# Attention sums turned in blocks on VectorE, and two tiles' moments on ScalarE

### What is the reference?

```python
msg = h_neigh[None, :, :] + E[edge_types]
q = (h_target @ Wq.T + bq).reshape(Bt, H, DH)
k = (msg @ Wk.T + bk).reshape(Bt, Bn, H, DH)
v = (msg @ Wv.T + bv).reshape(Bt, Bn, H, DH)
scores = jnp.einsum('bhd,bnhd->bhn', q, k) / np.sqrt(DH)
mask = adjacency[:, None, :] == 0
attn = jax.nn.softmax(jnp.where(mask, -1e9, scores), axis=-1)
attn = jnp.where(mask, 0.0, attn)
out = jnp.einsum('bhn,bnhd->bhd', attn, v).reshape(Bt, d)
x = layernorm(x + out @ Wo.T + bo)      # eps 1e-5, no scale or shift
```

### Which lines change?

- VectorE turns the sums in blocks of 32x32 (`nc.vector.transpose`), with no transpose on TensorE either way: each head's strip of 32 partitions then holds target rows, and the features and the denominator lie along the free axis. The first four macro tiles are turned at once from SBUF into PSUM, macro tile 4 from SBUF into SBUF, and 5, 6 and 7 straight from the sums in PSUM.
- The sums are divided and turned back in groups of 4, 2 and 2 macro tiles. The projection of a tile takes two matmuls, one for each four heads, with Wo laid out in strips; Wo is loaded by a transfer of its own.
- The small number that guards the denominator enters by a matmul of one row ahead of the sums of macro tiles 5, 6 and 7, which before had it in the copy.
- ScalarE makes the moments of tiles 0 and 1 (a pass for the mean, a pass for the squares); VectorE makes those of tiles 2 and 3 as before.
- Masking: head 2 of macro tile 5 goes from GpSimd (which also keeps 3 and 1) to VectorE, head 0 of macro tile 7 from VectorE to TensorE. Several sums, scores and outputs get other banks, and the stores leave as tile 2, tile 3, tiles 0 and 1.

The diff, cut to its core (removed helpers stand in the kernel above):

```diff
-PARTS = [range(0, 2), range(2, 3), range(3, 4)]
+GROUPS = [range(0, 4), range(4, 6), range(6, 8)]
+COPIED = 5
+BY_ACT = range(0, 2)
 HEADS = [2, 3, 0, 1]
-POOL_HEADS = [[3, 1], [3, 0], [2, 3], [2, 3], [2, 3], [2, 3, 1], [2, 3], [2]]
-DVE_HEADS = [[], [1], [1], [1], [1], [], [0, 1], [0]]
+POOL_HEADS = [[3, 1], [3, 0], [2, 3], [2, 3], [2, 3], [3, 1], [2, 3], [2]]
+DVE_HEADS = [[], [1], [1], [1], [1], [2], [0, 1], []]
...
         def score_bank(m, g):
-            return [ps_u[0], ps_u[3], ps_s[2], ps_u[1]][g] if m == LASTM else ps_s[g]
+            return [ps_s[2], ps_u[3], ps_u[0], ps_u[1]][g] if m == LASTM else ps_s[g]
         def peaks_place(m):
-            return {0: ps_s[0], 1: slot(2), LASTM: slot(LASTM)}[m][:, 0:P]
+            return {0: ps_s[0], 1: slot(2), LASTM: score_bank(LASTM, 2)}[m][:, 0:P]
         def sum_of(m):
-            return (slot(m + 3) if m < 4 else [bank_of(LASTM, 1), ps_s[3], ps_s[0], ps_s[1]][m - 4])[:, 0:P]
-        turn_bank = [slot(LASTM), ps_u[0], ps_u[3]]
-        back_bank = [slot(LASTM), slot(LASTM), ps_s[3]]
-        out_bank = [ps_u[1], ps_s[0], ps_s[2]]
-        def part_of(i):
-            return max(i - 1, 0)
+            return (slot(m + 3) if m < 4 else [ps_u[3], ps_s[3], ps_s[0], ps_s[1]][m - 4])[:, 0:P]
+        turned = [slot(LASTM)[:].rearrange("p (m b j) -> p m b j", m=4, b=QUAD), o_turn[:, 4:6], o_turn[:, 6:8]]
+        inverse = [r_denom[:, 0:4, :], ps_s[3][:, 0:2 * QUAD].rearrange("p (m b) -> p m b", m=2), r_denom[:, 6:8, :]]
         def out_of(i):
-            return out_bank[part_of(i)][:, tile(i - PARTS[part_of(i)].start)]
+            return [slot(LASTM), ps_s[3], ps_s[2], ps_u[3]][i][:, 0:D]
...
+            sp.dma_start(vin_sb[:, D:3 * D], vin[:, D:3 * D]).then_inc(wo_in, 16)
...
-            for tiles, ready in zip(PARTS, y_ready):
-                sp.wait_ge(ready, len(tiles))
+            for tiles in (range(2, 3), range(3, 4), range(0, 2)):
+                for i in tiles:
+                    sp.wait_ge(y_ready[i], 1)
                 sp.dma_start(out_v[:, tiles.start:tiles.stop, :],
                              y_sb[:, tiles.start:tiles.stop, :]).then_inc(y_out, 16)
...
+            nc.gpsimd.memset(guard_row[:].rearrange("p (g j) -> p g j", g=QUAD)[:, :, 0:DH], 0.0).then_inc(guard_row_ready, 1)
+            nc.gpsimd.memset(guard_row[:].rearrange("p (g j) -> p g j", g=QUAD)[:, :, DH:STRIP], TINY
+                             ).then_inc(guard_row_ready, 1)
+            nc.gpsimd.memset(one_row[:], 1.0).then_inc(guard_row_ready, 1)
+            nc.gpsimd.memset(o_norm[:, :, :, DH:STRIP], 0.0).then_inc(pads_ready, 1)
...
-            act.dma_start(vin_sb[:], vin).then_inc(vin_in, 16)
+            act.dma_start(vin_sb[:, 0:D], vin[:, 0:D]).then_inc(vin_in, 16)
...
+            def moments(n):
+                i = BY_ACT[n]
+                act.wait_ge(projected[i], 1)
+                if n:
+                    act.wait_ge(squared, n)
+                nc.scalar.activation(centred[:], out_of(i), ACT.Identity, scale=-1.0 / D,
+                                     accum_out=less_mean[:, n, :]).then_inc(mean_taken, 1)
+                act.wait_ge(mean_taken, n + 1)
+                nc.scalar.activation(centred[:], out_of(i), ACT.Square, bias=less_mean[:, n, :],
+                                     accum_out=square_sum[:, n, :]).then_inc(squared, 1)
+            def deviation(i):
+                act.wait_ge(aggregated, i - BY_ACT.stop + 1)
+                nc.scalar.activation(std[:, i:i + 1, :], mean_var[:, i:i + 1, 1:2], ACT.Sqrt,
                                      bias=eps[:]).then_inc(std_ready, 1)
-            deviation(0)
-            copy_o(LASTM)
-            act.wait_ge(rstd_ready, 1)
+            moments(0)
+            moments(1)
+            act.wait_ge(squared, 2)
+            nc.scalar.activation(std[:, 0:2, :], square_sum[:], ACT.Sqrt, bias=eps[:], scale=1.0 / D).then_inc(std_ready, 1)
+            deviation(2)
+            deviation(3)
             act.wait_ge(off_ready, 1)
-            for i in PARTS[0]:
+            for i in BY_ACT:
                 nc.scalar.activation(y_sb[:, i, :], out_of(i), ACT.Identity, bias=mean_off[:, i, :],
-                                     scale=rstd[:, i, :]).then_inc(y_ready[0], 1)
-            copy_back(1)
-            copy_back(2)
-            deviation(1)
-            deviation(2)
+                                     scale=rstd[:, i, :]).then_inc(y_ready[i], 1)
...
+            def turn_copied(m0, m1, to):
+                for m in range(m0, m1):
+                    dve.wait_ge(o_copied[m], 1)
+                nc.vector.transpose(to.rearrange("p m b j -> p (m b j)"),
+                                    o_sb[:, m0:m1, :].rearrange("p m b -> p (m b)")).then_inc(o_turned, 1)
+            def turn_summed(m):
+                dve.wait_ge(summed, m + 1)
+                nc.vector.transpose(o_turn[:, m, :, :].rearrange("p b j -> p (b j)"), sum_of(m)).then_inc(o_turned, 1)
+            def invert(group):
+                dve.wait_ge(o_turned, [1, 3, 5][group])
+                nc.vector.reciprocal(inverse[group], turned[group][:, :, :, DH]).then_inc(inverted, 1)
+            def normalise(group):
+                ms = GROUPS[group]
+                dve.wait_ge(inverted, group + 1)
+                dve.wait_ge(pads_ready, 1)
+                out_ = o_norm[:, ms.start:ms.stop, :, 0:DH].rearrange("p m b j -> p (m b) j")
+                nc.vector.tensor_tensor(out_, turned[group][:, :, :, 0:DH].rearrange("p m b j -> p (m b) j"),
+                                        inverse[group].rearrange("p m (b o) -> p (m b) o", o=1)
+                                                      .broadcast_to(list(out_.shape)),
                                         ALU.mult).then_inc(o_ready, 1)
...
+            def turn_back(group):
+                ms = slice(GROUPS[group].start, GROUPS[group].stop)
+                dve.wait_ge(o_ready, group + 1)
+                nc.vector.transpose(o_back[:, ms, :].rearrange("p m b -> p (m b)"),
+                                    o_norm[:, ms, :, :].rearrange("p m b j -> p (m b j)")).then_inc(back_ready, 1)
+            def moments(i):
+                dve.wait_ge(projected[i], 1)
+                nc.vector.bn_stats(stats[:, i, :], out_of(i)).then_inc(stats_ready, 1)
+                dve.wait_ge(stats_ready, i - BY_ACT.stop + 1)
+                nc.vector.bn_aggr(mean_var[:, i, :], stats[:, i, :]).then_inc(aggregated, 1)
...
-            for p in range(3, MACROS):
+            for p in range(3, LASTM):
                 unit_max(p, range(QUAD))
-                if p == LASTM:
-                    normalise(0)
-                    add_peaks(LASTM)
                 for g in DVE_HEADS[p - 2]:
                     mask_probs(p - 2, g)
+            unit_max(LASTM, [0, 1])
+            for g in DVE_HEADS[LASTM - 2]:
+                mask_probs(LASTM - 2, g)
+            unit_max(LASTM, [2, 3])
+            dve.wait_ge(unit_maxed[0], MACROS)
+            turn_copied(0, 4, turned[0])
+            invert(0)
+            add_peaks(LASTM)
+            normalise(0)
+            turn_copied(4, 5, o_turn[:, 4:5])
             for g in DVE_HEADS[LASTM - 1]:
                 mask_probs(LASTM - 1, g)
-            copy_o(5)
-            copy_back(0)
-            for g in DVE_HEADS[LASTM]:
-                mask_probs(LASTM, g)
-            copy_o(6)
-            moments(0)
-            invert_deviation(0)
+            turn_back(0)
+            turn_summed(5)
+            invert(1)
+            normalise(1)
+            turn_back(1)
+            turn_summed(6)
+            turn_summed(LASTM)
+            invert(2)
+            normalise(2)
+            turn_back(2)
+            moments(2)
+            moments(3)
+            invert_deviation(slice(0, 2), 1)
             dve.wait_ge(rstd_ready, 1)
-            nc.vector.scalar_tensor_tensor(mean_off[:], mean_var[:, 0:2, 0:1], -1.0, rstd[:, 0:2, :], ALU.mult,
-                                           ALU.mult).then_inc(off_ready, 1)
-            normalise(1)
-            normalise(2)
-            moments(1)
-            moments(2)
-            invert_deviation(1)
-            finish(2)
-            invert_deviation(2)
-            finish(3)
+            nc.vector.tensor_tensor(mean_off[:], less_mean[:], rstd[:, 0:2, :], ALU.mult).then_inc(off_ready, 1)
+            invert_deviation(slice(2, 3), 2)
+            finish(2, 2)
+            invert_deviation(slice(3, 4), 3)
+            finish(3, 3)
...
             def bank_free(m, g):
                 if m == LASTM:
-                    if g == 2:
+                    if g == 0:
                         exp_done(m - 1, 2)
                     else:
                         for u in range(QUAD):
                             pe.wait_ge(unit_maxed[u], MACROS)
                         if g == 1:
                             pe.wait_ge(o_copied[4], 1)
+                        elif g == 2:
```

(140 more changed lines are left out.)

### What does the profiler show before the change?

How to read it: one execution, slowest core, us unless ns; L and a number is a source line. 1 busy time by engine, 2 the same in 40 slices (tenths; PEclk the granted TensorE clock), 3 DMA queues, 4 the chain that set the end, 5 groups by cost and what they waited for, 6 DMA issues and landing times.

```text
span 48.7 us, 1777 instructions
## 1 busy us (share of the span) xinstructions
PE 43.7 (90%) x684; PEld 32.7 (67%) x684; DVE 33.5 (69%) x116; ACT 31.6 (65%) x64; POOL 24.7 (51%) x27
## 2 busy tenths in 40 slices
PE   0999999999999999999999999999999999989100
PEld 0338859555868498699699697797858778847000
DVE  2604168979706998969989959999812994692930
ACT  0009635832444998969959949959459999484400
POOL 4800000069037495896966947939999991000000
PEclk9999999999999999999999999999999999999975
DMA  0499998996000011110010110110000000002111
GB/s 0 84 360 288 337 376 175 270 386 243 15 13 0 0 7 1 1 1 14 0 1 0 1 8 13 1 1 13 0 0 0 13 0 0 0 0 64 43 54 54
DMA packets 6231, 3.46 MB, mean 71 GB/s; under 512 B 3152, under 2 KB 5840, under 8 KB 6224
## 3 DMA queue, kind: packets, MB, share of 16 engines
q1 hardware_dynamic: 5360, 2.50, 19.0%
q10 hardware_dynamic: 864, 0.85, 6.4%
HBM read 3.08 MB, written 0.26 MB: 69 GB/s over the span
## 4 chain that ended last, share of the span: by engine, by line
PE 85%; DVE 7%; ACT 1%; issue 1%
PE ps_s L607 22%; PE ps_u L534 16%; PE ps_u L627 11%; PE ps_s L531 5%; PE ps_s L528 5%; PE ps_u L525 5%; PE ps_s L627 4%; PE ps_s L591 4%; PE ps_s L720 2%; DVE y_sb L483 2%; DVE stats L471 2%; PE ps_u L563 2%; PE ps_u L653 1%; PE ps_u L658 1%; PE ps_u L641 1%
## 5 line engine op out<-in xcount | busy, mean ns | idle before, releaser
L420 DVE CUSTOM_DVE_ANT_0 masked<-ps_u,mask_max 128x512 bf16<-128x512 f32 x32 | 20.4, 687 | 4.3 <-issue 2.0
L262 POOL TENSOR_TENSOR probs<-probs,adj_t_sb 128x512 int32<-128x512 int32 x16 | 20.0, 1273 | 4.9 <-ACT probs L296 4.9
L534 PE MATMUL ps_u<-k_sb,q_sb 32*128 32x512 f32 (+1 forms) x80 | 16.2, 532 | 0.0
L296 ACT ACTIVATE probs<-ps_s 128x512 f32<-128x512 f32 x23 | 12.2, 598 | 4.0 <-PE ps_s L607 3.9
L607 PE MATMUL ps_s<-q_sb,k_sb 32*128 32x128 f32 x160 | 9.9, 281 | 0.0
L607 PEld LDWEIGHTS ps_s<-q_sb,k_sb 32*128 32x128 f32 x160 | 8.7, 186 | 0.2 <-issue 0.2
L534 PEld LDWEIGHTS ps_u<-k_sb,q_sb 32*128 32x128 f32 x80 | 5.9, 184 | 2.8 <-issue 2.1
L246 POOL TENSOR_SCALAR mask_t<-adj_t_sb 128x512 bf16<-128x512 int32 x1 | 1.9, 1928 | 7.9 <-DMA adj_t_sb<-adj_t 7.9
L627 PE MATMUL ps_u<-probs,v_ones 128*32 128x128 f32 x160 | 5.4, 276 | 0.0
L607 PE MATMUL ps_s<-qs,k_sb 32*128 32x128 f32 x72 | 5.2, 279 | 0.0
L607 PEld LDWEIGHTS ps_s<-qs,k_sb 32*128 32x128 f32 x72 | 4.6, 186 | 0.4 <-DVE qs L432 0.4
(11 more groups left out here) (89 smaller groups left out, 54.8 us busy)
## 6 DMA issues: line engine op xcount, KB each, us to landing
adj_t_sb<-adj_t SPq DMA_DIRECT2D x2, 512.0 KB, 8.6
adj_sb<-adj SPq DMA_DIRECT2D x3, 256.0 KB, 8.2
q_sb<-peak SPq DMA_DIRECT2D x20, 0.5 KB, 2.0
kin_sb<-kin ACTq DMA_DIRECT2D x1, 194.0 KB, 2.9
qin_sb<-qin ACTq DMA_DIRECT2D x1, 192.0 KB, 5.5
qin_sb<-qin SPq DMA_DIRECT2D x1, 129.5 KB, 2.7
kin_sb<-kin SPq DMA_DIRECT2D x1, 128.0 KB, 3.1
kin_sb<-kin ACTq DMA_DIRECT2D x1, 128.0 KB, 3.3
```

The lines of the kernel that those rows point to most:

```text
L262: nc.gpsimd.tensor_tensor(p, p, adj_t_sb[:, :, tile(m // 2)], ALU.mult).then_inc(pool_masked, 1)
L296: nc.scalar.activation(to, s, ACT.Exp, scale=SCALE).then_inc(exped, 1)
L420: nc.vector.tensor_tensor_reduce(masked[:, g, :], bank_of(m, g)[:], mask_max[:, m // 2, :], 1.0, FLOOR, ALU.add, ALU.max, to).then_inc(uni ...
L534: return nc.tensor.matmul(bank_of(m, g)[:, cols], q_sb[strip(g), m % 2, tile(m // 2)], k_sb[strip(g), m % 2, cols], start=True, stop=True)
```

### How fast was the old version?

| what | value |
|---|---|
| time, median of 3 runs | 50.96 (50.45 to 51.49) |
| the profiled execution's own time | 50.5 |
| its span in the profile | 48.7 |
| TensorE busy | 43.7 (90%) |
| VectorE busy | 33.5 (69%) |
| ScalarE busy | 31.6 (65%) |
| GpSimd busy | 24.7 (51%) |
| chain that ended last, share of the span | TensorE 85%, VectorE 7%, ScalarE 1% |
| a masking on VectorE, 128x512 (L439), mean | 0.684 |
| a masking on GpSimd, 128x512 (L262), mean | 1.273 |
| table load on ScalarE ahead of the roots (L353) | 1.28 |
| issue of one store of the output (L231), median | 0.349 |
| issue to landing: the store of 128 KB, of 64 KB | 1.8, 1.5 |

### What happened to the run time?

Run time went up by 0.8%.

| | before | after |
|---|---|---|
| time, median of 20 runs each | 50.69 (50.22 to 52.44) | 51.31 (50.74 to 52.98) |
| ratio after over before | | 1.008, 95% interval 1.005 to 1.011 |
| span of the profiled execution | 48.70 | 48.95 |

The account below looks back on a forecast made before the run. TensorE was taken to set the pace up to the tail. Last sums about 0.8 earlier, less 0.1 given back in the tail, made about -0.7: 50.2 us predicted, range 49.4 to 51.0.

Parts of the forecast that it names:

- I give back 0.1 there: Tail: three stores leave close together, largest last, 0.35 per issue, landing 1.8 later; 0.1 of the gain is given back.
- The last sums end about 0.8 earlier: TensorE before the last sums: removed turns, turn back and second tile's work, less added matmuls, end them about 0.8 earlier.
- 0.45 was counted: TensorE: of the 0.59 freed by four turns, 0.45 counts, since macro tile 6's scores still need exponentials.
- The third mask matmul was put at 0.27: TensorE before the last sums: one more mask matmul adds about 0.27, half of the 0.54 for two.
- the guard matmuls and the wider projection: TensorE before the last sums: two guard matmuls and a wider projection add an estimated 0.2.
- VectorE's new work fits into its 1.23: VectorE before the shift: masking 0.68, 512-wide turn 0.65 and a reciprocal fit into its 1.23 wait and the gap before.
- The tail does not get shorter: After the last sums: small turns replace transposes and copies, but moments, three reciprocals and two finishes still queue on VectorE.
- The rival that was feared: Tail: turns take twice the estimate (some 0.65 more) and ScalarE reloads a 1.28 table, making 52.2 us; slower overall had 0.12.
- the 0.65 that was put for 512: VectorE before the shift: a 512-wide turn takes 0.65, put after the masking of as many elements.

### Why was the prediction wrong?

The kernel became slower, by a ratio of 1.008 (1.005 to 1.011), because half of the output, the 128 KB of tiles 0 and 1, is now stored at the very end, together with the other half. In the kernel before that store was issued at 43.83 and landed 1.8 later, out of the way when the last tile was finished at 46.74; 1.96 us lay behind that. In the kernel after tiles 0 and 1 are ready at 46.04, their store goes third, at 46.72, and 2.72 us lie behind the last finish at 46.23. The computing ahead of that became 0.34 shorter, counted from the start of the value projection (a point that both kernels pass with the same work behind it), and 0.76 is more than 0.34. With the store of tiles 0 and 1 issued early, from another tile so that their true rows were not stored, and all computing kept, 1.95 lay behind the finish and the ratio was 0.987 (0.980 to 0.994). With the kernel before's stores alone put in the new order, 2.70 lay behind its finish (ratio 1.010, 0.998 to 1.022).

Point by point:

- **"I give back 0.1 there" (the tail): this step failed, and without it the kernel would have become faster.** The prediction saw that the three stores leave close together and that the last to go is the largest, with the right numbers for each (0.35 for an issue, 1.8 to land). It put 0.1 for the whole tail without a working; 0.35 for an issue ahead of it and 1.8 in place of 1.5 to land would have given 0.65. Measured, the stores cost 0.76: the last store leaves 0.49 behind the last finish in place of 0.03, which is 0.46, and takes 0.3 longer to land, as the 128 KB also do by themselves (1.8 against 1.5). Neither the order nor the one queue holds all of that. With the large store in the middle 2.49 remained behind the finish. With the large store issued by ScalarE, in the run that also left the guard out, 2.49 remained too, and a 64 KB store took up to 2.1 to land in place of 1.5. What holds it is how late the 128 KB become ready, amid the other two stores. What should have been asked is what delays tiles 0 and 1. Tile 1's projection stands behind the last sums. The scaling needs `mean_off`, which now stands on VectorE behind the moments of tiles 2 and 3, and on ScalarE it also stands behind the roots of tiles 2 and 3, the last of which runs from 44.99 to 45.28.
- **"The last sums end about 0.8 earlier": they begin 0.14 earlier**, counted from the value projection. The direction was right and the sizes were off; this is the second step that failed, by 0.66. Of the 0.59 that TensorE's turns of the sums took, 0.35 was left at the scores of macro tile 6 (0.45 was counted): TensorE waits 0.17 for one of VectorE's maxima, and not for the exponentials as was thought, and the sums of macro tile 4 take 0.07 longer. The third mask matmul was put at 0.27; the three take 0.97 where two took 0.54; one now waits for ScalarE's exponential, whose bank it writes. The largest part of the miss is the guard matmuls and the wider projection, which were put at 0.2 together. The three guards ahead of the last sums show 0.37 in the chain (0.05, 0.16 and 0.16), and the projection 0.45 in place of 0.22; with the three guard matmuls left out the part from the value projection to the end fell by 0.28.
- **"VectorE's new work fits into its 1.23", the time that VectorE waited ahead of the shift of the last macro tile's queries: right.** The shift no longer waits, and it ends 0.30 earlier than before, counted from the value projection.
- **"The tail does not get shorter": its computing did, by 0.2.** From the end of the last sums to the last finish it was 4.30 before (42.44 to 46.74) and is 4.09 (42.14 to 46.23). So the computing by itself won 0.34 in all, and the stores lost 0.76.
- **The rival that was feared, slow turns and a second table load, did not come.** The turns take 0.72 for 512 columns, 0.45 for 256 and 0.28 to 0.32 for 128, near the 0.65 that was put for 512. ScalarE loads one table ahead of the roots, as before, and none between square and root. The Trainium skill ("VectorE: DVE Perf Modes", section "The three transpose paths") gives 311 ns for 128x128 in bf16. The turns of that size here are in f32, and their 0.28 to 0.32 is about the same.
- **The load of Wo was not the reason.** With Wo loaded together with Wv as before, the ratio was 1.012 (1.004 to 1.020) and the part from the value projection to the end was 36.56, the same as after. Nor is the start needed to explain the ratio: the 0.42 that the traces differ behind it is 0.8%.

The two misses are of like size (0.66 too little for the stores, 0.66 too much for the sums), and with the 0.2 that the tail's computing won, either alone would have left the kernel some 0.24 (half a per cent) faster than before. It took both to make it slower. Open is how much a true fix would bring: computing the offset of tiles 0 and 1 ahead of the moments of tiles 2 and 3 was not tried. By the order of ScalarE's instructions it would not be enough on VectorE alone, since the scaling would still stand behind the roots of tiles 2 and 3. The run with the early store, 0.77 shorter than the kernel after, shows what such a fix could bring if the store left as early as there.

### What carries over to other kernels?

At the end of a kernel, follow the output bytes as well as the instructions: what counts is how much still has to leave when the last result is ready, and a change that delays an early part of the output to the end can pay for it even when every computing step ends sooner. Before changing the order or the queue of such stores, ask when their data become ready and what small operation that waits for, on every engine that it passes. To compare traces whose starts differ by more than the effect, take a common point behind the start as zero.

### What did the runs show of the hardware?

- A store of 64 KB landed 1.5 after its issue in the kernel before. Issued 0.44 behind a store of 128 KB on the same queue it took 1.7 (large store in the middle), and issued 0.14 behind it from the other queue 2.1 (large store issued by ScalarE, no guard). The 128 KB took 1.8 alone, 1.8 as the last of three on one queue (kernel after), and 2.0 where the 64 KB came from the other queue.
- On one queue a store whose data were ready left 0.40 to 0.47 after the issue ahead of it (46.26 to 46.72 in the kernel after, 47.22 to 47.62 in the kernel before with the large store last), with 0.35 to 0.40 for that issue itself.
- A matmul of a single row and 128 columns (the guard) shows 0.05, 0.16 and 0.16 in the chain, against 1.01 for 32 passes of the sums; leaving out all three saved 0.28.
- ScalarE's sum along the row is read out by an instruction of its own, 0.19 each time, four times in the kernel after.
- From trace to trace the start varies more than the whole effect: the value projection began at 12.39 to 14.48 us, also among kernels whose instructions up to there are the same. Behind it, up to the last finish, the traces of the kernel after, of the one with Wo loaded with Wv and of the one with the early store all took 33.84, and one with a late transfer of a maximum 34.14; the two of the kernel before took 34.18 and 34.29. What sets the start was not followed.
